# Grouping of the key and value matmuls and the point at which the next weights are requested

## What was changed

On TensorE the third key and value group is run before the first point instead of after it, and the fifth and sixth before the second point instead of after it. On SyncE the load of w_kv for pair t + 2 is issued ahead of the round of the second point instead of the third. The loads of xt and w_q stay behind the third point's round.

```diff
@@ sync
             for t in range(3, PAIRS):
                 for point in range(POINTS):
-                    streams = point == 2 and 5 <= t + 2 < PAIRS
-                    if streams:
+                    streams = 5 <= t + 2 < PAIRS
+                    if streams and point == 1:
                         load_kv(t + 2)
                     for j, r in in_flight(t, point):
                         chunk(j, r)
-                    if streams:
+                    if streams and point == 2:
                         load_rest(t + 2)
@@ tensor
                 kv_chunk(t, 0)
                 kv_chunk(t, 1)
+                kv_chunk(t, 2)
                 if t == 1:
                     pe.wait_ge(S["par_in"], SMALLS * 16)
                 if a >= 0:
                     turn_qk(a)
                 between(t, 0)
-                kv_chunk(t, 2)
                 kv_chunk(t, 3)
                 if a >= 0:
                     scores(a)
-                between(t, 1)
                 kv_chunk(t, 4)
                 kv_chunk(t, 5)
+                between(t, 1)
                 own_queries(t, 0)
                 own_queries(t, 2)
```

## The program it belongs to

```python
q = einsum('bnf,nfd->bnd', flat, Wq) + bq      # each patch n has its own 768 x 192 weights
k = einsum('bnf,nfd->bnd', flat, Wk) + bk
v = einsum('bnf,nfd->bnd', flat, Wv) + bv
scores = einsum('bnd,cnd->nbc', q, k) / sqrt(192)
attn = einsum('nbc,cnd->bnd', softmax(scores), v)
att = layernorm(attn) * ln_g + ln_b + flat @ p1_w + p1_b
h = softmax(att @ w0 ... @ w4 + att @ p2_w + biases)
# then, 4 times 16 patches: a recurrence M <- M - coef kn^T over the tokens, 12 heads of 64
# then the feed-forward block with a layer norm; both are added to h
```

## Where the time went without the edit

| what | value |
|---|---|
| median of 3 runs | 521.9 us (520.74 to 522.1) |
| profiled execution, its own time | 519.25 us |
| its span, slowest core | 517.0 us (cores 507.7 to 517.0) |
| busy share PE, PEld, DVE, ACT, POOL | 82%, 49%, 41%, 25%, 17% |
| chain that ended last | PE 46%, DMA 34%, DVE 11%, issue 3% |
| of that, waiting for xt | 25% |
| read from HBM | 140.85 MB |
| issue to landing, median: w_kv, w_q, xt | 14.2, 15.3, 12.3 us |

### Profiler output for the unedited kernel

The page is one execution under the profiler, slowest core; times in us unless marked ns, Lnnn a source line. Parts: engine busy times, 40 slices in busy tenths (PEclk is TensorE's granted clock), DMA queues, the critical chain, the costliest instruction groups (busy, mean ns, idle before and its releaser), DMA issues.

```text
span 517.0 us, 9761 instructions; the slowest of 8 cores (507.7 to 517.0 us)
## 1 busy us (share of the span) xinstructions
PE 422.7 (82%) x3932; PEld 255.2 (49%) x3932; DVE 213.4 (41%) x546; ACT 129.7 (25%) x358; POOL 89.7 (17%) x154
## 2 busy tenths in 40 slices
PE   0552999969896969889695999998879999987974
PEld 0221578665453435444253645545446555565762
DVE  0001110211788312544722236647232565678872
ACT  0001101101111234223030743322227322243621
POOL 0000000000400110413110134040100340415622
PEclk9957899998998979989796999999979999999996
DMA  8999999999998999999979989999899999001110
GB/s 239 329 337 339 338 333 341 349 329 336 334 327 280 305 338 318 311 342 315 319 265 316 345 313 330 356 290 358 258 318 353 318 327 353 10 1 16 18 16 16
DMA packets 29019, 142.65 MB, mean 276 GB/s; under 512 B 14256, under 2 KB 15664, under 8 KB 20144
## 3 DMA queue, kind: packets, MB, share of 16 engines
q1 hardware_dynamic: 28976, 142.04, 83.0%
HBM read 140.85 MB, written 1.18 MB: 275 GB/s over the span
## 4 chain that ended last, share of the span: by engine, by line
PE 46%; DMA 34%; DVE 11%; issue 3%; POOL 3%; ACT 2%; SPq 0%; POOLq 0%; DVEq 0%; ACTq 0%
PE PS L391 41%; DMA xt<-in_x 25%; DMA i_scratch<-region 4%; PE PS L394 4%; DMA region<-n_scratch 3%; POOL region L1183 2%; DMA n_scratch<-region 2%; DVE region L1482 1%; DVE region L1473 1%; PE PS L612 1%; DVE region L1478 1%; ACT probs L1065 1%; DVE region L1502 1%; DVE region L1496 1%; DVE cw_sum L1381 1%
## 5 line engine op out<-in xcount | busy, mean ns | idle before, releaser
L391 PE MATMUL PS<-w_kv,xt 128*64 128x384 f32 x768 | 160.2, 543 | 64.6 <-DMA xt<-in_x 64.6
L391 PEld LDWEIGHTS PS<-w_kv,xt 128*64 128x64 f32 x768 | 50.4, 147 | 122.0 <-DMA xt<-in_x 67.3
L391 PE MATMUL PS<-region 64*64 64x64 f32 (+6 forms) x1208 | 78.0, 272 | 3.2 <-issue 1.2
L391 PEld LDWEIGHTS PS<-region 64*64 64x64 f32 (+4 forms) x1208 | 69.1, 148 | 8.0 <-issue 5.6
L1065 ACT ACTIVATE probs<-PS,nmax 32x64 f32<-32x64 f32 x64 | 19.5, 305 | 204.7 <-DVE nmax L1733 203.9
L1723 DVE TENSOR_TENSOR pair_kT<-PS,params 96x256 f32<-96x256 f32 x32 | 13.4, 420 | 112.7 <-PE PS L391 112.7
L1183 POOL TENSOR_TENSOR region<-region,powers 128x12 f32<-128x12 f32 (+4 forms) x31 | 46.5, 1500 | 56.8 <-DVE region L1569 45.0
L1254 POOL COPY x_own<-xt 128x48 f32<-128x48 f32 x64 | 14.2, 275 | 214.2 <-DMA xt<-in_x 157.4
L391 PE MATMUL PS<-weights,region 128*128 128x192 f32 (+7 forms) x160 | 49.0, 437 | 1.6 <-ACT region L1103 0.9
L391 PE MATMUL PS<-w_q,xt 128*32 128x192 f32 x768 | 44.6, 336 | 0.0
L391 PEld LDWEIGHTS PS<-weights,region 128*128 128x128 f32 (+2 forms) x160 | 26.7, 190 | 12.4 <-issue 8.9
(11 more groups left out here) (233 smaller groups left out, 483.5 us busy)
## 6 DMA issues: line engine op xcount, KB each, us to landing
w_kv<-in_Wkv SPq DMA_DIRECT2D x32, 2304.0 KB, 14.2
w_q<-in_Wq SPq DMA_DIRECT2D x32, 1152.0 KB, 15.3
xt<-in_x SPq DMA_DIRECT2D x32, 384.0 KB, 12.3
region<-in_w SPq DMA_DIRECT2D x3, 2304.0 KB, 39.6
weights<-in_weights SPq DMA_DIRECT2D x1, 4012.0 KB, 46.6
params<-in_params SPq DMA_DIRECT2D x1, 1217.0 KB, 19.0
region<-in_folds SPq DMA_DIRECT2D x1, 608.0 KB, 20.6
region<-in_w0T SPq DMA_DIRECT2D x1, 579.0 KB, 31.4
```

What stands on the lines that cost most here:

```text
L391: return nc.tensor.matmul(dst, lhsT, rhs, start=first, stop=last)
```

## Measured

Change in run time: +1.2%.

The changed kernel took 529.0 us at the median (lowest run 525.9) against 521.9 before. The ratio is 1.0122, with a 95% interval of 1.008 to 1.0165. That is 6.4 us of 521.9; the forecast was 520.4. Runs in which the cores of one die showed a lower clock and took some per cent longer (here one of 558.4 us) are left out of this ratio and of all that follow. The profiled execution took 529.56 us, its slowest core 527.4 us. Between the spans of this pair of traces the difference is 10.4 us, so the traces are used here to place the loss and the ratios to size it.

What follows compares the result with a forecast made beforehand. The stream of weights, and nearly as tightly TensorE, was taken to bound the kernel. From 521.9 us, minus 3.5 for earlier requests and a filled wait, plus 2 for the later store, came 520.4 us, range 516.5 to 524.5.

Steps and rivals of the forecast that it cites:

- The store behind the load: Round writing n_scratch, two chunks: store lands later behind the 6.9 us load, gather and x leave later; 2 x 1 us lost.
- The chain through the inverse takes up half of that: At 264 to 268 us, 3 us of empty engines while x waits absorb half of the roughly 2 us store delay.
- The gain of 3.5 us from earlier requests and a filled wait: Three token chunks: keys and values requested 2 us earlier, TensorE's 1.35 us wait filled; at most 5.7 us, counted 3.5.
- the old hole: At 200 to 204 us DMA engines 0.80 busy, 244 GB/s, before a late request; worth some 1.2 us, once per chunk.
- No other work is added: Whole kernel: the change adds or removes no other work; no time was counted for this.
- The tail is untouched: End of the kernel: the change leaves it as it was; no time was counted.
- The rival of 525 us: Store costs its full 3 us twice, early requests bring little: 525 us; slower by over 0.3% had chance 0.29.

## Looking back

### Why the prediction was wrong

The prediction was 520.4 us, a little faster: 521.9 less 3.5 us for weights requested earlier, plus 2 us for a store that lands later. The kernel became 1.2% slower, 6.4 us. The larger part of this is that in two steps a 96 KB store was put behind a 2304 KB load while SyncE held the next loads until that store had landed: with the store put back ahead of the load, and all else changed, the ratio fell from 1.0122 to 1.0051, by 3.7 us. The other 2.7 us came with the new matmul order: with it alone, and SyncE's queue as before, the ratio was 1.0057 and 1.0051, measured twice. Of the 7.9 us between forecast and result, 6.2 lie where it counted a gain and 1.7 in the price of the store.

- **The store behind the load: right mechanism, size too small.** The prediction named it and set it at 2 us in each of two chunks, half absorbed by the chain through the inverse, 2 us in all. The position of the store measured 0.7% (3.7 us) with the new matmul order and 1.0% (5.3 us, from two runs) with the old one. The step that failed is the price at the hole. The load of x was said to leave about 2 us after the engines have run dry, and it left 2.6 us after their share had fallen to 0.09 (at 247.5 us). But the engines had thinned out from 245 us on and filled again only by 251.5: the share was 0.65 and 0.30 in the two windows from 244 to 252 us, 4 x 0.35 + 4 x 0.70 = 4.2 us of idle engines. TensorE's wait for the x of pair 16, the first behind the hole, grew from 4.57 to 8.56 us; with the store put back it was 5.25. The gather could leave at 249.64 us, 2.1 us after the share had fallen to 0.09. The Trainium skill, DMA: Bandwidth & Descriptors (Anatomy of one DMA — SWDGE (gpsimd) path), puts most of a fixed cost of about 2 us, for transfers on GpSimd's path, into the write receipt after the last byte. This store went through SyncE's queue; its pause is of that size, but no run here splits it.
- **"The chain through the inverse takes up half of that": wrong.** TensorE began pair 16 3.8 us late and pair 18, behind that chain, 4.5 us late (283.20 us instead of 278.67). The gather did win 4.5 of the store's 6.4 us back, but the second scratch store took 13.6 us instead of 11.4.
- **The gain of 3.5 us from earlier requests and a filled wait: not there, and the step that missed by most.** The request at 201.38 us did move to 199.38, and the DMA share at 200 to 204 us rose from 0.80 to 1.08 (the old hole was worth 0.8 us by its share and 1.1 us by its GB/s, not 1.2). But the load of x behind it left at 202.77 us, where it had left at 202.85, and it is for x that TensorE waits. The 1.35 us in which TensorE had waited for VectorE were filled too, and the next load of x left 1.4 us earlier (211.78 against 213.22 us), but TensorE could begin pair 14 only 13.9 us after that, instead of 12.7. Its wait for the x of pair 14 was 2.48, 2.08 and 1.79 us in three traces with the new matmul order, and 1.72 and 2.08 us in two with the old: no shorter. With the new order alone the kernel was slower by 0.57% (0.2 to 0.94), about 3 us, where this term should have made it faster. The requests leave earlier only because the sixth key and value group runs earlier, so no run shows what they are worth alone.
- **"No other work is added": true of the work, wrong of its order.** The prediction put the order itself at nothing. The fifth and sixth key and value groups now run ahead of the second point's round, which in step 22 holds the Gram products that the chain through the inverse starts from. TensorE before:

```profile
333.19 0.89 PE L391 MATMUL PS<-region 64*64 64x128 f32 x24
334.00 1.51 PE L391 MATMUL PS<-w_kv,xt 128*64 128x384 f32 x8
```

and in the changed kernel:

```profile
337.36 1.51 PE L391 MATMUL PS<-w_kv,xt 128*64 128x384 f32 x8
338.80 0.89 PE L391 MATMUL PS<-region 64*64 64x128 f32 x24
```

  Measured from the load of x for pair 20, the Gram products start 1.6 us later and the store of n_scratch leaves 0.8 us later. Before, VectorE came to them only at 334.87 us, after its steps for the attention of the pair before and 0.8 us past their end; now it waits for them (in brackets):

```profile
339.75 1.02 DVE L1627 TENSOR_TENSOR region<-PS,params 128x384 f32<-128x384 f32 x2 [0.23 <-PE PS L391]
```

  The two pieces of this kind that the traces show, 0.8 and 1.0 us, are less than the 3 us of the new matmul order; where the rest lies stays open.
- **The tail is untouched:** right. It took 80.0 us after the last of these stores, 80.6 before.
- **The rival of 525 us** counted the store at its full 3 us in both chunks and little for the early requests. It came nearer to the time, but its 6 us for the store are more than the 3.7 to 5.3 us measured, and it too had no price for the matmul order.
- **A small slip in the units:** the profile's KB are of 1024 bytes, so a pair takes 11.7 us at 335 GB/s, not 11.5, and the load of keys and values 7.0 us, not 6.9. Nothing hangs on it.

What delays the landing is not only the order within one queue. With the store issued from ScalarE's queue it still landed after 11.2 us in the first chunk and 9.6 in the second (12.8 and 13.1 us from SyncE's queue behind the load, 6.4 and 5.7 ahead of it), and the ratio was 1.0198; why that kernel is slower still stays open. The Trainium skill, DMA: Bandwidth & Descriptors (Queues, rings and completion order), says that the semaphore's increment lands only after every earlier write of that DMA engine, across its queues; by that rule a queue of its own doesn't take the store's landing past the load, and the trace agrees: it came forward by 1.6 and 3.5 us only. That this ordering and not mere sharing of the engines is at work wasn't isolated.

And it is the held stream that costs, not the late data: with the loads of x and queries' weights issued ahead of the wait, the store landed after 13.8 us, later still, TensorE's wait for the x of pair 16 fell from 8.56 to 4.92 us, and the ratio was 1.0052, no more than with the matmul order alone.

### What to carry to other kernels

Before a bulk load is moved up in a queue, list the small transfers behind it whose landing something waits for, and count about the whole time of the load onto each (here a load of 7.0 us added 6.4 and 7.3 us); then see what the waiting engine holds back meanwhile. Expect a gain from an earlier request only if it is the one for which the next step waits last; here the weights came earlier, x did not, and nothing was gained. A filler matmul moved ahead of a round can delay the first link of a latency chain, even on an engine that does the same work in all; how much of that counts depends on the slack behind it (here 1.6 us became 0.8). And where two orders of a queue are compared, write both out: here a loop that looked quite different moved a transfer in two steps only.

### What the runs showed of the hardware

- The first 96 KB store of n_scratch, cut into short runs, landed 6.4 us after its issue in the kernel before, and 12.7 us after it when 2304 KB had been requested 3 us ahead; the second took 5.7 and 13.0 us.
- In the second case the first one landed about 2 us after the engines had all but stopped (DMA share 0.09 from 247.5 us on, 0.03 and 3 GB/s from 248 to 250 us, landing before 249.64):

```profile
246.00:248.00 2.00, 0.90 (x12) 0.49 (x12) 1.97 (x2) 0.56 (x2) 1.48 (x1) 1.00 0.43 83
248.00:250.00 2.00, 0.00 (x0) 0.00 (x0) 0.29 (x1) 0.00 (x0) 0.00 (x0) 0.94 0.03 3
```

- The issue of a transfer is not always short: it is 0.33 us for a load of x as a rule, but 9.36 us right behind the scattered store with the load of w_kv still ahead of both (7.58 in the second chunk), and 5.4 to 8.2 us for the first w_kv behind i_scratch in most traces. In that time SyncE can issue nothing else.
- Moving the small store to ScalarE's queue brought its landing forward only in part (11.2 us in the first chunk, 9.6 in the second, against 12.8 and 13.1).
